# Second FFN's gate as scaled partial sums of two passes, with the first FFN's tap jobs one per four tiles

### What is the reference?

```python
def dequant(q, s, g=128):          # q: [out, in], s: [out, in // 128]
    O, In = q.shape
    return (q.reshape(O, In // g, g).astype(s.dtype) * s[:, :, None]).reshape(O, In)
Wg, Wu, Wd = dequant(gate_q, gate_s), dequant(up_q, up_s), dequant(down_q, down_s)
gate_score = silu(einsum('bsh,ih->bsi', x, Wg))
intermediate = gate_score * einsum('bsh,ih->bsi', x, Wu)
return einsum('bsi,hi->bsh', intermediate, Wd)
# layer 0: W = t * s[:, None] (t ternary);  each layer: x = x + s * silu(ffn(layernorm(x)))
# layer 1's convolution of q has 3 taps; the kernel adds weight tiles of taps beforehand ("mixed")
```

### What does the change do?

In the second FFN the gate's tiles are no longer scaled. ScalarE makes `w_hi` of the integers themselves, and TensorE does two passes for each of the 4 input tiles (8 matmuls instead of 12), each input tile into a bank of its own; three banks are used in turn (`FG`, `FG + 1`, `FU + 1`), so the up product keeps one bank. ScalarE takes the first three partial sums out of their banks with their scale (`parts`), GpSimd adds these three, VectorE multiplies the fourth by its scale in its bank and adds the rest (`whole_gate`), and ScalarE does the Silu of that. ScalarE makes the hidden tile's high part (`hidden_high`) of f after the second partial sum of f+1. VectorE scales the up tiles alone. In the first FFN of batch 0 the tap jobs stand one per four tiles, and the stores of half of the late jobs are waited for later than the start of the qkv projection; the two buffers of the late jobs change places.

```diff
@@ -493,11 +504,11 @@
              14: (("store", 2),), 18: (("store", 3),)}
-MIX_IN_FFN = {12: (("load", 4), ("load", 5)), 14: (("load", 6),), 16: (("load", 7),),
-              20: (("store", 4), ("load", 8)), 23: (("store", 5), ("load", 9)), 27: (("store", 6), ("load", 10)),
-              30: (("store", 7), ("load", 11)), 34: (("store", 8), ("load", 12)), 37: (("store", 9), ("load", 13)),
-              41: (("store", 10), ("load", 14))}
-MIX_IN_QKV = {1: (("store", 11), ("load", 15)), 3: (("store", 12),), 5: tuple(("store", job) for job in range(13, 16))}
+MIX_IN_FFN = {12: (("load", 4), ("load", 5)), 15: (("load", 6),), 18: (("load", 7),),
+              22: (("store", 4), ("load", 8)), 26: (("store", 5), ("load", 9)), 30: (("store", 6), ("load", 10)),
+              34: (("store", 7), ("load", 11)), 38: (("store", 8), ("load", 12)), 41: (("store", 9), ("load", 13))}
+MIX_IN_QKV = {1: (("store", 10), ("load", 14)), 2: (("store", 11), ("load", 15)),
+              5: tuple(("store", job) for job in range(12, N_MIX))}
@@ -1529,12 +1541,17 @@
+def gate_bank(f, k):
+
+    return (FG, FG + 1, FU + 1)[(KX * f + k) % 3]
+
+
 def ffn_in(pe, m, s, at, kind, f, which):
     for k in range(KX):
-        mm = ffn_times(pe, m, kind, n, m.ps[:, (FG, FU)[which] + f % 2, :], k, m.xh[:, k, :], m.xl[:, k, :],
+        mm = ffn_times(pe, m, kind, n, m.ps[:, (FG, FU)[which] + (f % 2 if kind == 0 else 0), :], k, m.xh[:, k, :], m.xl[:, k, :],
                        k == 0, k == KX - 1)
@@ -1558,18 +1575,39 @@
+    def gate_groups(o, f):
+
+        n = gate_tile(1, f)
+        tile_split(pe, s, o.at, n)
+        for k in range(KX):
+            q = KX * f + k
+            if q == 0:
+                pe.wait_ge(s.s2_copied, b * KX + 3)
+            elif q == 1:
+                pe.wait_ge(s.s2_copied, b * KX + KX)
+                if b + 1 < NB:
+                    pe.wait_ge(s.ln_sd, (b + 1) * 2 + 1)
+            elif q >= 3:
+                pe.wait_ge((s.gate_part if (q - 3) % KX < KX - 1 else s.gate_sum),
+                           o.p * 3 + ((q - 3) // KX * 3 + ((q - 3) % KX + 1 if (q - 3) % KX < KX - 1 else 3)))
+            mm = ffn_times(pe, m, 0, n, m.ps[:, gate_bank(f, k), :], k, m.xh[:, k, :], m.xl[:, k, :], True, True)
+            if k < KX - 1:
+                mm.then_inc(s.gate_mm, 1)
+        mm.then_inc(s.w_used, 1)
+
     def stage(o, f, _):
         n = o.base + first_tile(f)
-        if f >= 2:
+        if kind == 1:
+            gate_groups(o, f)
+            if f:
+                pe.wait_ge(s.ff_h, o.h + f)
+            ffn_in(pe, m, s, o.at, 1, f, 1)
+        elif f >= 2:
             pe.wait_ge(s.ff_h, o.h + (f - 1))
-        elif kind == 0 and f == 1:
+        elif f == 1:
             pe.wait_ge(s.sd_ready, (b + 1) * NJ + 1)
-        elif kind == 1:
-            pe.wait_ge(s.s2_copied, b * KX + (f + 3))
-            if f == 1 and b + 1 < NB:
-                pe.wait_ge(s.ln_sd, (b + 1) * 2 + 1)
         for which in range(2):
-            if kind == 1 or f >= 2 or (f, which) == (1, 1):
+            if kind == 0 and (f >= 2 or (f, which) == (1, 1)):
                 ffn_in(pe, m, s, o.at, kind, f, which)
@@ -1583,11 +1621,35 @@
+    def hidden_high(o, f):
+
+        act.wait_ge(s.ff_h, o.h + (f + 1))
+        if f >= 2:
+            act.wait_ge(s.w_used, o.at.tiles + (o.base + first_tile(f) + RING))
+        act.activation(m.hh[:, f % 2, :], m.hf[:, f % 2, :], ACT.Copy).then_inc(s.ff_hh, 1)
+
+    def stage1(o, f, _):
+
+        n = o.base + first_tile(f)
+        if f == 0:
+            act.wait_ge(s.gate_s_loaded, (b + 1) * 16)
+        for k in range(KX - 1):
+            act.wait_ge(s.gate_mm, o.p * (KX - 1) + ((KX - 1) * f + k + 1))
+            act.activation(m.parts[:, k, :], m.ps[:, gate_bank(f, k), :], ACT.Copy,
+                           scale=column(m.gate_s, KX * f + k)).then_inc(s.gate_part, 1)
+            if k == 1 and f:
+                hidden_high(o, f - 1)
+        for k in (RING,) if f == 0 else range(2, 5):
+            if first_tile(f) + k < N_FFN:
+                make_hi(act, m, s, o.at, n + k)
+        act.wait_ge(s.gate_sum, o.p * 3 + (3 * f + 3))
+        act.activation(m.gs[:, f % 2, :], m.gs[:, f % 2, :], ACT.Silu).then_inc(s.ff_gs, 1)
+
     def stage(o, f, col):
         make_next = [n + RING + k for k in range(tiles) if n + RING + k < o.base + N_FFN]
-        if kind == 0 and f < 2:
+        if f < 2:
             make_next = [n + RING + k for k in range(1, 3)] if f else []
@@ -1636,15 +1696,22 @@
     if k >= RING:
-        dve.wait_ge(s.lo_ready, at.los + (lo_number(n - RING) + RAW + 1))
-    dve.tensor_tensor(m.w_f[:, n % RING, :], m.raw[:, n % RAW, :].bitcast(I32), m.q_scale[:, k % QRING, :],
+        dve.wait_ge(s.lo_ready, at.los + (lo_number(n - 3 * RING if k > RING else BASE_FFN1 + 1) + RAW + 1))
+    dve.tensor_tensor(m.w_f[:, k % RING, :], m.raw[:, n % RAW, :].bitcast(I32), m.q_scale[:, k % QRING, :],
                       ALU.mult).then_inc(s.w_scaled, 1)
 def ffn_dve(dve, m, s, b, kind):
-    def add_down(o, f):
-
-        for k in range(KX):
+    def whole_gate(o, f):
+
+        dve.wait_ge(s.w_used, o.at.tiles + (gate_tile(1, f) + 1 + RING))
+        dve.wait_ge(s.gate_sum, o.p * 3 + (3 * f + 2))
+        dve.scalar_tensor_tensor(m.gs[:, f % 2, :], m.ps[:, gate_bank(f, KX - 1), :], column(m.gate_s, KX * f + KX - 1),
+                                 m.parts[:, 2, :], ALU.mult, ALU.add).then_inc(s.gate_sum, 1)
+
+    def add_down(o, f, tiles=range(KX)):
+
+        for k in tiles:
             if k < KX - 1:
@@ -1660,16 +1727,20 @@
         if kind == 1:
-            for k in range(2 if f == 0 else 3):
-                if n + RING + k < o.base + N_FFN and not down_tile(n + RING + k):
-                    scale_tile(dve, m, s, o.at, n + RING + k)
+            if f + 1 < MF:
+                scale_tile(dve, m, s, o.at, up_tile(1, f + 1))
             if f >= 2:
-                add_down(o, f - 2)
+                add_down(o, f - 2, range(2))
+            if f == 0:
+                dve.wait_ge(s.gate_s_loaded, (b + 1) * 16)
+            whole_gate(o, f)
+            if f >= 2:
+                add_down(o, f - 2, range(2, KX))
         dve.wait_ge(s.ff_hh, o.h + (max(f - 1, 0) + 1))
-        dve.scalar_tensor_tensor(m.hf[:, f % 2, :], m.ps[:, FU + f % 2, :], column(m.fs, MF + col) if kind == 0 else 1.0,
+        dve.scalar_tensor_tensor(m.hf[:, f % 2, :], m.ps[:, FU + (f % 2 if kind == 0 else 0), :], column(m.fs, MF + col) if kind == 0 else 1.0,
                                  m.gs[:, f % 2, :], ALU.mult, ALU.mult).then_inc(s.ff_h, 1)
@@ -1702,18 +1773,20 @@
-    kind = 1
-    start = Stage(pool, b, kind)
-    for k in range(RING):
-        make_lo(pool, m, s, start.at, start.base + k)
+    make_lo(pool, m, s, Stage(pool, b, 1).at, up_tile(1, 0))
     def stage(o, f, _):
-        n = o.base + first_tile(f)
-        for k in range(2 if f == 0 else 3):
-            if n + RING + k < o.base + N_FFN and not down_tile(n + RING + k):
-                make_lo(pool, m, s, o.at, n + RING + k)
-
-    run_stages(pool, b, kind, stage)
+
+        a = m.parts
+        pool.wait_ge(s.gate_part, o.p * 3 + (3 * f + 2))
+        pool.tensor_tensor(a[:, 1, :], a[:, 0, :], a[:, 1, :], ALU.add).then_inc(s.gate_sum, 1)
+        pool.wait_ge(s.gate_part, o.p * 3 + (3 * f + 3))
+        pool.wait_ge(s.gate_sum, o.p * 3 + (3 * f + 1))
+        pool.tensor_tensor(a[:, 2, :], a[:, 1, :], a[:, 2, :], ALU.add).then_inc(s.gate_sum, 1)
+        if f + 1 < MF:
+            make_lo(pool, m, s, o.at, up_tile(1, f + 1))
+
+    run_stages(pool, b, 1, stage)
@@ -1992,6 +2065,9 @@
         act.wait_ge(s.v_dve, b * MQ + (t + 1))
+        if t == 2:
+            for i in range(2, 4):
+                act.wait_ge(s.mixed_stored[i], N_MIX // 4 * 32)
         act.activation(v_all(m, t, 0), v_full(m, t), ACT.Copy).then_inc(s.v_hi, 1)
@@ -2420,10 +2496,10 @@
                 scan_pool(pool, m, s, b)
-                mix_all(pool, m, s, b, range(MIX_EARLY, N_MIX - 1))
+                mix_all(pool, m, s, b, range(MIX_EARLY, 13))
                 for k in range(RING):
                     make_lo(pool, m, s, at, A_QKV + k)
-                mix_all(pool, m, s, b, range(N_MIX - 1, N_MIX))
+                mix_all(pool, m, s, b, range(13, N_MIX))
                 att_pool(pool, m, s, b)
@@ -2552,8 +2628,8 @@
     a["fs"] = np.concatenate(fs, 1)
-    sc = [g[k].reshape(MF, P, KX).transpose(0, 2, 1).reshape(MF, 512) for k in ("L1_ffn_gate_s", "L1_ffn_up_s")]
-    a["q_scales"] = np.stack(sc, 1).reshape(N_SCALED, 512)
+    a["q_scales"] = g["L1_ffn_up_s"].reshape(MF, P, KX).transpose(0, 2, 1).reshape(N_SCALED, 512)
+    a["gate_s"] = g["L1_ffn_gate_s"].reshape(MF, P, KX).transpose(1, 0, 2).reshape(P, MF * KX)
     a.update(attention_arrays(g))
```

More of the change, by code:

```diff
@@ L53 @@
 RAW = 6
-QRING = 4
+QRING = 2
 N_BC = 2 * G
@@ L66 @@
 N_ALL = BASE_FFN1 + N_FFN
-N_SCALED = 2 * MF
+N_SCALED = MF
 N_LO = BASE_FFN1 - N_FFN + N_SCALED
```

(38 more changed lines are left out.)

### What does the profiler show before the change?

One profiled execution on the slowest core, in us unless ns is written; L12 is line 12 of the kernel. 1 busy time (PEld: TensorE's weight loads), 2 busy tenths in 40 slices (PEclk: granted clock), 3 DMA queues, 4 the chain that ended last, 5 costly groups with the idle time before them and its releaser, 6 DMA issues.

```text
span 2658.6 us, 43656 instructions
## 1 busy us (share of the span) xinstructions
PE 2536.0 (95%) x15678; PEld 2059.1 (77%) x15678; DVE 2077.0 (78%) x3214; ACT 1479.9 (56%) x3046; POOL 1526.0 (57%) x1098
## 2 busy tenths in 40 slices
PE   6899999999999889999989999999999999999998
PEld 4788888888887668967867888888888876798686
DVE  4899999999996267564788999999999953675547
ACT  5656555565555445475465655556555555545743
POOL 5576666666664546853355666666666620477532
PEclk9999999999999989999999999999999999999999
DMA  5444444444434744522624444344444433355053
GB/s 172 143 147 149 155 155 144 141 154 155 154 137 138 243 163 124 169 64 67 187 95 135 155 155 150 139 155 151 155 155 140 145 115 119 90 145 149 2 154 119
DMA packets 175605, 370.93 MB, mean 140 GB/s; under 512 B 21024, under 2 KB 22560, under 8 KB 174880
## 3 DMA queue, kind: packets, MB, share of 16 engines
q1 hardware_dynamic: 168768, 357.64, 40.7%
q10 hardware_dynamic: 6624, 10.51, 1.1%
HBM read 356.67 MB, written 11.40 MB: 138 GB/s over the span
## 4 chain that ended last, share of the span: by engine, by line
PE 76%; DVE 14%; ACT 4%; issue 3%; DMA 2%; POOL 0%; SPq 0%; ACTq 0%; DVEq 0%
PE ps L358 13%; PE ps L360 13%; PE ps L359 13%; PE ps L1115 4%; PE ps L1137 4%; PE ps L1139 4%; PE ps L1138 4%; PE ps L1527 3%; PE ps L1528 3%; PE ps L1103 3%; PE ps L1120 3%; PE ps L1091 2%; DVE ps L1315 2%; DVE s_tok L1369 2%; PE ps L1904 1%
## 5 line engine op out<-in xcount | busy, mean ns | idle before, releaser
L542 POOL TENSOR_TENSOR w_lo<-raw,w_hi 128x512 fp32r<-128x512 f32 x612 | 902.3, 1485 | 399.5 <-ACT w_hi L535 390.6
L535 ACT ACTIVATE w_hi<-raw 128x512 fp32r<-128x512 f32 (+1 forms) x724 | 452.9, 628 | 434.9 <-PE ps L1139 188.2
L358 PE MATMUL ps<-xl,w_hi 128*128 128x512 f32 x1472 | 595.9, 405 | 15.6 <-DVE xl L619 7.2
L360 PE MATMUL ps<-xh,w_hi 128*128 128x512 f32 x1472 | 577.1, 392 | 0.0
L359 PE MATMUL ps<-xh,w_lo 128*128 128x512 f32 x1472 | 575.6, 391 | 0.0
L1315 DVE TENSOR_TENSOR_SCAN ps<-eL,ident 128x512 f32<-128x512 f32 x256 | 458.7, 1792 | 0.5
L1224 ACT ACTIVATE Xd<-Xk,to_end 128x64 f32<-128x64 f32 x768 | 222.0, 338 | 355.9 <-DVE Xk L1307 355.9
L1427 POOL TENSOR_TENSOR yacc<-yacc,ysq 128x512 f32<-128x512 f32 x112 | 145.1, 1296 | 432.5 <-ACT ysq L1243 432.5
L358 PEld LDWEIGHTS ps<-xl,w_hi 128*128 128x128 f32 x1472 | 277.8, 189 | 79.3 <-issue 11.2
L360 PEld LDWEIGHTS ps<-xh,w_hi 128*128 128x128 f32 x1472 | 277.2, 188 | 61.5
L359 PEld LDWEIGHTS ps<-xh,w_lo 128*128 128x128 f32 x1472 | 278.2, 189 | 55.8 <-issue 2.6
(11 more groups left out here) (255 smaller groups left out, 5069.0 us busy)
## 6 DMA issues: line engine op xcount, KB each, us to landing
raw<-in_wf SPq DMA_DIRECT2D x548, 256.0 KB, 4.2
eL<-step_decay SPq DMA_DIRECT2D x128, 512.0 KB, 4.0
eC<-chunk_decay SPq DMA_DIRECT2D x128, 384.0 KB, 4.5
raw<-in_wi SPq DMA_DIRECT2D x168, 256.0 KB, 2.7
raw<-mixed SPq DMA_DIRECT2D x64, 256.0 KB, 2.6
q_scale<-in_q_scales SPq DMA_DIRECT2D x56, 256.0 KB, 3.6
taps_late<-in_wf SPq DMA_DIRECT2D x18, 256.0 KB, 3.4
taps_first<-in_wf SPq DMA_DIRECT2D x18, 256.0 KB, 3.9
```

What stands on the lines that cost most here:

```text
L358: pe.matmul(out, hi, xlo, start=first, stop=False)
L360: return pe.matmul(out, hi, xhi, start=False, stop=last)
L535: act.activation(m.w_hi[:, n % RING, :], src, ACT.Copy).then_inc(s.hi_ready, 1)
L542: pool.tensor_tensor(m.w_lo[:, n % RING, :], src, m.w_hi[:, n % RING, :].bitcast(F32), ALU.subtract).then_inc(s.lo_ready, 1)
```

### What were the times without the change?

| | before |
|---|---|
| time, median of 3 runs | 2659.09 us (2659.02 to 2660.56) |
| profiled execution, its own time | 2660.38 us |
| span of the profile | 2658.6 us |
| PE busy | 2536.0 us (95%) |
| DVE busy | 2077.0 us (78%) |
| ACT busy | 1479.9 us (56%) |
| POOL busy | 1526.0 us (57%) |
| chain that ended last | PE 76%, DVE 14%, ACT 4%, issue 3%, DMA 2% |

### What did the forecast say?

The prediction took a closed loop through the second FFN's stage, 8.35 us against 7.30, as the bound: 2659 us before, plus 24 for two FFNs, minus 4 for the tap jobs, gives 2679 us, range 2658 to 2692.

### Faster or slower?

New time over old: 1.0241, so slower.

The changed kernel takes 2722.24 us (median of 4 runs, 2720.48 to 2730.82), beside 2659.25 us for the kernel before on the same chip. The ratio is 1.0241, with a 95% interval of 1.0229 to 1.0254: 63 us slower. The forecast was 2679 us, with 2658 to 2692 as range.

A forecast was written before the change was run, and what follows sets the result against it.

The forecast's parts named there:

- TensorE's matmuls are not what bounds the new kernel: Second FFN: 4 of a stage's 32 matmuls go, 0.91 us, so TensorE alone would need 6.39 us a stage.
- The order of the high part closes a loop: Second FFN: high part of f waits for gate f+1's second partial sum, closing a one-stage loop; TensorE waits about 2 us.
- The length of the loop, 8.35 us against 7.30: Second FFN stage: TensorE 1.6, partial sum 0.7, high part 0.64, low part 1.09, scaling 0.64 to 1.0, bank operations 3.5 us.
- GpSimd's stretching: Inside the second FFN's loop: VectorE's low part, stretched by GpSimd, was taken at 1.09 us.
- The number of stages: Loop binds from stage 2: eleven stages an FFN at 1.05 us cost 11.6 us; 12 us an FFN overall, 24 in all.
- the first two giving back 1.8 us: Start of each second FFN: the first two stages, before the loop binds, give back 1.8 us.
- The tap jobs give back about 4 us: First FFN: one tap job fewer and more room between jobs give back about 4 us, once.
- The other side that the prediction named: Second FFN: high part and bank additions overlap better, TensorE stays dense; 25 us less, 2634 us; chance of faster 0.13.

### Why was the prediction right in its direction and wrong in its size?

**Main cause.** The change makes the high part of hidden tile f on ScalarE only after the second partial sum of the next gate. So one stage of the second FFN became a closed loop: VectorE's last addition of down sums, TensorE's down product and the start of the next gate, ScalarE's partial sums and high part, VectorE's low part, scaling and additions. GpSimd's new sums fall on VectorE's low part and scaling inside that loop and stretch both, and TensorE's granted clock falls in most of its stages. The stage went from 7.30 to 10.17 us, the mean of ten stages in each of the two FFNs. With the high part alone moved back into its own stage, the same work took 2671.7 us instead of 2722.2 (the kernel before: 2661.1 beside it), and the stage 7.54 us. With the order left as it was and GpSimd's sums made over 8 of 512 columns, it took 2664.5 us and the stage 7.70 us. So it is the loop and the sums inside it together that cost the 63 us, and neither alone.

**TensorE's matmuls are not what bounds the new kernel: right.** Four of 32 matmuls a stage went, and the kernel still became slower. TensorE made 56 matmuls in 20 us instead of 89.

**The order of the high part closes a loop: right.** VectorE waited 2.5 to 3.8 us a stage for it, its only wait, and each step of a stage of 9.48 us at full clock starts when the step before it lets it. With the high part back in its own stage that wait was 0.70 us.

**The length of the loop, 8.35 us against 7.30: wrong, mis-sized.** The low part was taken at 1.09 us and measured 1.37; the scaling was put between 0.64 and 1.0 us and measured 1.78. From start to start the two took 2.99 us, where the sum had 1.09 and, by the middle of its two bounds, 0.82: this is 1.08 of the 1.82 us by which the measured stage of 10.17 exceeds 8.35. The clock, below, is 0.69, and the other terms together came within 0.05. Their stretches are 1.78 us longer than without the sums: with GpSimd's sums over 8 of 512 columns the loop stayed and the stage was 7.70 us. The prediction did name GpSimd's stretching, but with the size that it had while GpSimd made low parts, not where the new sums would fall. They start when the second partial sum is out, which is also when the high part starts, so they meet both of VectorE's operations on two SBUF inputs in every stage. The timelines show how: the first sum ends at 1308.10 us (1306.80 + 1.30) and the low part, begun at 1307.28, ends 0.55 us after it; the second ends at 1309.80, and the scaling, begun at 1308.57, ends 0.55 us after it. The ends follow the sums' ends and not the operations' own starts, which reads as VectorE's operation waiting for the sum's end. The Trainium skill, "SBUF — State Buffer", section "SBUF: two separate sides", says that VectorE with two SBUF inputs and GpSimd take their shared ports as an exclusive lock for a whole instruction, not as a split of bandwidth; the trace agrees, with these two pairs of ends.

**TensorE's clock: a term that was missing.** The new waits leave gaps in TensorE. In the stage around 1294 us the granted clock was half, 1.2 GHz, from about 1293 to 1296 us: from the start of `hf` to ScalarE's first partial sum it took 2.44 us, and 1.36 us one stage later at 2.4 GHz. This is 1.08 us in the loop. TensorE had stood still for 1.49 and 0.59 us just before, but also for 1.50 and 0.59 us in the next stage, where the clock stayed. Of the twenty stages counted, eight took 9.5 us with a granted clock of 0.96 to 1.00, and twelve took 10.5 to 10.7 us with 0.82 to 0.88; the mean of 10.17 is 0.69 over 9.48. So the 2.87 us that a stage gained are 0.40 from the loop itself (7.70 - 7.30), 1.78 from the sums upon it, and 0.69 from the clock. That the clock fell because of the gaps is an inference. It rests on both edits that shortened them: with the high part back in its own stage, or with the small sums, the gap of 1.49 us is gone, one of 0.46 to 0.60 us a stage is left, and the granted clock is 1.00 in the middle of the FFN (1290 to 1330 us).

**The number of stages: right; the first two giving back 1.8 us: not seen.** From the first to the last hidden tile, an FFN took 125.5 and 125.1 us instead of 91.0 and 93.1: together 66.5 us more, where 24 were forecast. The loop of 8.35 us was applied to eleven stages of each. Ten of them, from the third to the thirteenth tile, make 28.7 of the 34.4 us in the first batch and 28.7 of the 32.0 in the second, so most of the miss is in the length and not in the count. From the first hidden tile to the second it took 2.9 and 0.7 us longer than before, where the first two stages were to give back 1.8. The 66.5 us less the 5.5 of the tap jobs are 61 of the 63 us measured.

**The tap jobs give back about 4 us: right.** One job per four tiles, put alone on the kernel before, took 2655.6 us against 2661.1: 5.5 us less. Of the two parts of the change this one pays.

**The other side that the prediction named, a TensorE without gaps and 25 us less: not reached.** Even with the high part in its own stage and most of the GpSimd sums left out, the stage was 6.70 us and not 6.39, and the whole 18 us faster than before, 5.5 of which are the taps' by their own run.

### What carries over to other kernels?

When work moves from the engine that is full to three others, list for one stage which operation waits for which, in the program order of each engine, and add up every closed path; the longest is the new length, however idle each engine looks. An operation that ends a stage (here the high part) should not be queued behind the next stage's work on an engine, unless the path through it has slack. Then lay GpSimd's new operations on the same time line: where they meet VectorE's operations with two SBUF inputs inside that path, take the wait until GpSimd's end as the price, and not a busy share.

### What did the runs show that had not been expected?

The two costs do not add. The kernel with neither, with the high part in its own stage and the sums over 8 of 512 columns, took 2643.2 us. The closed loop alone, with small sums, cost 21 us over that (2664.5), the full sums alone 29 us (2671.7), and the two together 79 us (2722.2), where 50 would be their sum. With the loop opened the sums also left VectorE's low part and scaling, which took 0.69 and 0.68 us again.

Operations that read a bank were not stretched by GpSimd at all: the additions to `fx` took 0.735 us before and 0.736 us in the changed kernel, although GpSimd's low part (from 1291.12 to 1292.41 us) lay over some of them, while `hl` grew from 1.09 to 1.37 us and `w_f` from 0.68 to 1.78 us. The Trainium skill, "Perfetto Trace Analysis", section "Optimizing Scalar/DVE Operations", warns that work offloaded from VectorE to GpSimd may not help because of the read port they share; here the gate's sums were such work, and they cost VectorE 1.78 us a stage.

The wait that a row names can be that of another. TensorE's down product at 1291.13 us is put down to `w_hi` by the trace, but that `w_hi` belongs to a later up tile; the addition to `fx` that frees its bank had begun at 1290.25 us, and such an addition takes 0.74 us.
